# Seven slots in place of five for split weight chunks in an eight-core transformer block

## The diff under test

The number of slots of `wh` and `wl` goes from five to seven. The two more pairs take 4096 floats of each partition, which come out of an unused stretch (`gap`) between the tensors of the rest and the slots; the slots' end stays where it is, and the added ones lie over memory that held tensors of the front. Everything that is written with `NSPLIT` follows: the slot of a chunk, the chunk for whose use ScalarE waits, and how many splits ScalarE and VectorE do ahead of the statistics of h.

```diff
-GAP = 5824
+GAP = 1728
...
-NRAW, NSPLIT = 6, 5
+NRAW, NSPLIT = 6, 7
```

## The computation

```python
h = s4d_kernel(log_dt, x, B, inv_A_real, A_imag, 1024)   # h: 16 x 128 x 1024
n = layernorm(h)
q, k, v = n @ wq.T, n @ wk.T, n @ wv.T                   # 32 query heads, 8 key and value heads of 128
q, k = rotary(q), rotary(k)
probs = softmax(causal(q @ k.T / sqrt(128)))             # each key head serves 4 query heads
h = h + (probs @ v) @ wo.T
n = layernorm(h)
h = h + n @ W.T + bias + sum_e(coeffs * scales * (n @ A_e.T) @ B_e.T)
```

## Where the time went without the edit

| what | before |
|---|---|
| median time | 361.32 us |
| profiled execution, its own time | 362.11 us |
| its span (slowest of 8 cores, 357.0 to 360.3) | 360.3 us |
| TensorE matmul busy | 339.8 us (94%) |
| TensorE weight load busy | 297.0 us (82%) |
| VectorE / ScalarE / GpSimd busy | 250.9 / 212.8 / 77.4 us |
| TensorE's share of the chain that ended last | 87% |
| TensorE matmul busy, 62 to 95 us | 33.00 of 33 us |
| 95 to 120 us | 23.47 of 25 us |
| 120 to 300 us | 180.00 of 180 us |
| 300 to 330 us | 29.83 of 30 us |

### One profiled run, no edit

The page is one execution under the profiler, slowest core; times in us unless marked ns, Lnnn a source line. Parts: engine busy times, 40 slices in busy tenths (PEclk is TensorE's granted clock), DMA queues, the critical chain, the costliest instruction groups (busy, mean ns, idle before and its releaser), DMA issues.

```text
span 360.3 us, 6473 instructions; the slowest of 8 cores (357.0 to 360.3 us)
## 1 busy us (share of the span) xinstructions
PE 339.8 (94%) x2522; PEld 297.0 (82%) x2522; DVE 250.9 (70%) x398; ACT 212.8 (59%) x409; POOL 77.4 (21%) x92
## 2 busy tenths in 40 slices
PE   5799397999989999999999999999999999999996
PEld 5654166888989889989989989989988998787984
DVE  4858966756768837837856874893883786878923
ACT  2668166554677828827845763872872875676510
POOL 0662905000224104203301401310510321000000
PEclk9689689999999999999999999999999999999999
DMA  7941035497443663573472464354356342573303
GB/s 160 289 128 32 2 73 116 110 300 282 172 138 120 165 227 118 174 235 103 138 246 100 144 203 181 118 180 171 118 178 231 117 166 72 178 251 94 118 0 116
DMA packets 20526, 54.64 MB, mean 152 GB/s; under 512 B 6288, under 2 KB 7696, under 8 KB 20368
## 3 DMA queue, kind: packets, MB, share of 16 engines
q1 hardware_dynamic: 20496, 54.23, 47.9%
HBM read 51.08 MB, written 2.10 MB: 148 GB/s over the span
## 4 chain that ended last, share of the span: by engine, by line
PE 87%; DVE 8%; DMA 2%; ACT 1%; issue 1%; SPq 0%; DVEq 0%; POOL 0%
PE acc L887 13%; PE acc L889 13%; PE acc L888 13%; PE proj L887 11%; PE proj L889 11%; PE proj L888 11%; PE score L1004 4%; DVE lt L433 3%; DVE waves L456 3%; PE turn L1013 2%; DMA freqs<-in_freqs 2%; PE pair L704 1%; PE turn L887 1%; PE res L716 1%; PE turn L888 1%; PE turn L889 1%
## 5 line engine op out<-in xcount | busy, mean ns | idle before, releaser
L1243 DVE TENSOR_TENSOR wl<-raw,wh 128x1024 fp32r<-128x1024 f32 x90 | 108.1, 1220 | 14.9 <-ACT wh L1088 14.4
L1088 ACT ACTIVATE wh<-raw 128x1024 fp32r<-128x1024 f32 x90 | 93.2, 1055 | 25.4 <-PE acc L889 14.8
L887 PE MATMUL proj<-xh,wh 128*128 128x256 f32 x336 | 96.2, 286 | 0.0
L889 PE MATMUL proj<-xh,wl 128*128 128x256 f32 x336 | 93.8, 279 | 0.0
L888 PE MATMUL proj<-xl,wh 128*128 128x256 f32 x336 | 93.8, 279 | 0.0
L888 PEld LDWEIGHTS proj<-xl,wh 128*128 128x128 f32 x336 | 63.3, 188 | 0.4
L887 PEld LDWEIGHTS proj<-xh,wh 128*128 128x128 f32 x336 | 63.2, 188 | 0.4
L889 PEld LDWEIGHTS proj<-xh,wl 128*128 128x128 f32 x336 | 63.2, 188 | 0.0
L1147 ACT ACTIVATE prob<-prob,stat 128x128 f32<-128x128 f32 x64 | 25.0, 391 | 54.0 <-DVE stat L1331 54.0
L887 PE MATMUL acc<-wh,oh 128*128 128x512 f32 x128 | 50.4, 394 | 0.0
L888 PE MATMUL acc<-wl,oh 128*128 128x512 f32 x128 | 50.0, 390 | 0.0
(11 more groups left out here) (205 smaller groups left out, 494.7 us busy)
## 6 DMA issues: line engine op xcount, KB each, us to landing
raw<-in_stream SPq DMA_DIRECT2D x92, 512.0 KB, 4.6
qsc<-qsc SPq DMA_DIRECT2D x4, 256.0 KB, 4.0
h_rows<-hx SPq DMA_DIRECT2D x8, 128.0 KB, 2.2
h<-h_rows SPq DMA_DIRECT2D x8, 128.0 KB, 3.6
out<-h SPq DMA_DIRECT2D x3, 256.0 KB, 2.0
bias<-in_bias SPq DMA_DIRECT2D x1, 512.0 KB, 5.4
steps<-in_steps SPq DMA_DIRECT2D x1, 384.0 KB, 6.8
out<-h SPq DMA_DIRECT2D x2, 128.0 KB, 1.9
```

The source lines that it names most:

```text
L887: mm(out, wah, bh, start=start, stop=False)
L889: return mm(out, wal, bh, start=False, stop=stop)
L1088: nc.scalar.activation(dst, src, ACT.Copy).then_inc(done, 1)
L1243: v.tensor_tensor(dst, src, hi.bitcast(F32), ALU.subtract).then_inc(done, 1)
```

## On the chip

New time over old: 1.0092, so slower.

The changed kernel takes 364.62 us (median of four runs, 364.23 to 365.24) where the kernel before takes 361.18 us in the comparison (four runs, 360.94 to 362.1): a ratio of 1.0092, 95% interval 1.0068 to 1.0116. It is slower by 3.4 us, and the predicted range ended at 363.0 us. The profiled execution took 364.89 us, and its slowest core is core 7.

A forecast was written before the change was run, and what follows sets the result against it. The prediction took TensorE, busy almost without a gap from 62 us on, to bound the kernel, not the slots: zero gain, plus a 0.4 us wait for the diagonals, 361.32 + 0.4 = 361.7 us, range 360.8 to 363.0 us.

The forecast's parts named there:

- more slots give TensorE nothing to take: From the front's end to the last matmul: TensorE never waits for a split chunk, so the slots' gain is zero.
- the path would be hit at the diagonals: Behind the front: VectorE does low parts of chunks 6 to 8 earlier, so diagonals are ready at 84.06 us, not 77.97.
- the chain of durations: On VectorE: chunk 7's low part ends at 78.62 us, statistics at 81.95, chunk 8's low part at 83.18, diagonals at 84.06.
- the wait would be 0.35 us: TensorE before the spread: diagonals ready at 84.06 us, asked for at 83.71; some 0.35 us, 0.4 with hand-overs.
- TensorE asks for the diagonals at 83.71 us: Start of TensorE's predicted wait, read from the profile before; the diagonals were to be ready at 84.06 us.
- a later landing of chunk 7 passes in full to TensorE: Strongest slower way, slowest core: 6 us slack used up; 2 us delay gives 363.7 us. Slower by over 0.3%: chance 0.21.

## Afterwards

### Why the prediction was wrong

The main cause: the number of slots also sets how many splits of weight chunks VectorE does ahead of the layer norm's statistics. With seven, these 3.3 us of work stand behind the low parts (VectorE's half of a split) of chunks 6 and 7, which are still under way from HBM. TensorE then waited up to 2.5 us for the diagonals that are made from the statistics and that it spreads over the rows, and where it waited 2.1 us and more its granted clock fell to half for some 3 us behind the wait. In the slowest core of the profiled execution the wait was 2.12 us, and the fallen clock went with 1.6 us more. With the seven slots kept and the old order of splits and statistics restored the kernel took 360.63 us against 361.18; with five slots and the changed order it took 364.84 us beside 364.62 for the changed kernel and 361.51 for the one before; and with only the statistics moved ahead again it took 361.04 us against 361.18.

- That more slots give TensorE nothing to take, since it never waited for a split chunk: right as far as the times can tell. Seven slots with the old order of splits took 0.9992 of the time before (interval 0.9982 to 1.0001).
- That the path would be hit at the diagonals, through VectorE's program order: right, and so was the chain of durations. From the start of chunk 7's split to the ready diagonals it gave 84.06 - 76.29 = 7.77 us; the trace after has 7.65 us to the start of the spread. The Trainium skill, Advanced Engine Details and Errata, "Sequencer and Instruction Queues", has an engine's instruction wait in the engine's queue for its semaphore. The trace agrees as to the effect: VectorE sat 7.43 us in front of a split while the statistics behind it were ready to run.
- That the wait would be 0.35 us: wrong, and this is the first step that failed. The sum took the landing of chunk 7 from one core of one execution, the slowest core of the kernel before, where the split of the chunk began 12.35 us after the first value matmul. In the same trace the eight cores had 9.99 to 13.85 us. After the change the spread was late by that distance less 11.95 us; put to the cores of the kernel before, this gives 1.8 and 1.9 us in cores 4 and 6 and makes core 6, at 359.2 + 1.9 = 361.1 us of span, the slowest, ahead of core 3 at 360.3 + 0.4 = 360.7. That is 0.8 us in place of 0.4, some 362.1 us in all: the other cores would have shown the danger, but not yet the measured time. The landings also differ from one execution to the next. The largest distance among the eight cores was 13.85 us in the profile before, 14.58 and 14.36 us in two of the changed kernel, and 13.6 to 14.0 us in the other five. The slowest core after the change had 14.22 us and waited 2.12 us.
- That TensorE asks for the diagonals at 83.71 us: a small misreading. That is where the chain that ended last enters the spread; the spread starts at 83.54 us, and the prediction's own sum then gives a wait of 0.5 us.
- That a later landing of chunk 7 passes in full to TensorE, with 363.7 us for 2 us of it: the mechanism was right, but it was held for the side case, and it was priced too low. It left out the clock, the second step that failed. In the slowest core six matmuls took 0.43 us apart in place of 0.233 and the spread 1.09 us in place of 0.67, 1.6 us in all, with a granted clock of 0.50, the level of 1.2 GHz, from 86 to 88 us. The Trainium skill, TensorE: Matmul & The Clock Gate, "What's actually happening", knows two levels of the clock, 1.2 and 2.4 GHz, set by how busy TensorE has been. The traces agree with both levels. The clock fell behind the front in four cores of all the profiles, each time within 1.3 us of TensorE's return from a pause of 2.12 us or more. That the pause is the trigger rests on this. Nine matmuls added in the place of the wait kept the clock at 1.00 in every core, but without them the longest pause of that execution would have been an estimated 1.7 us, so they do not settle it.
- The sum for the profiled slowest cores: 360.3 us of span before, 0.8 us less for a front that ended earlier (63.11 against 63.94), 2.1 for the wait and 1.6 for the clock, is 363.2; measured 363.1.

What stays open is why chunk 7 is there for its split 9.9 us after the first value matmul in one core and 14.6 in another. Most of the difference lies behind the issue of its load: in the profile of the changed kernel the load was issued 4.6 to 5.6 us after the first value matmul in all eight cores, and from the issue to the split it took 5.3 us in core 3 and 9.0 us in core 5. Open is also why the same kernel, five slots in the changed order, took 362.73 us on one chip and 364.84 on another; the two sets of runs overlap. The spread of the landings was there in the kernel before, where 6 us of slack hid it. How much of the 3.4 us of the median is clock was read from the traces of the slowest cores, and not isolated by a comparison of medians.

### What to carry to other kernels

When a constant for buffer depth also stands in loop bounds, write out what order each engine's program gets, and look for short work on the path that moves behind a transfer under way: place it by when its data are ready, not by the depth of a ring. When slack is nearly used up, take the sum in every core of the trace, because the slowest core after the change need not be the slowest one before. And where a change opens a new pause of TensorE as long as the 2.1 to 2.5 us here, count in a possible fall of the clock behind it, here 1.6 us on top of 2.1.

### What the runs showed of the hardware

- Where TensorE's pause behind a long stretch of full work was 2.12, 2.16, 2.25 or 2.47 us, the granted clock went from 1.00 to about 0.50 within 1.3 us of its return, for about 3 us; where it was 0.24 to 1.81 us the clock stayed at 1.00. In one execution of the changed kernel the core with a pause of 2.16 us took 300.3 us from its first value matmul on, the core with 1.81 us took 298.2.
- The same load on eight cores comes at very different times of the core's own work: in one execution the split of chunk 7 began 9.87 us behind the first value matmul in core 3 and 14.58 us behind it in core 5.
